# Moving the square and the normalising pass of two layer norms from VectorE to ScalarE in an attention and FFN kernel

### What does this kernel compute?

```python
# x: (32, 2048, 1024) float32; 16 heads of 64
def attn(x):
    nx = (x - mu) * rsqrt(var + EPS) * gamma + beta
    q, k, v = nx @ Wq.T + bq, nx @ Wk.T + bk, nx @ Wv.T + bv
    q, k = softmax(q, axis=-1), softmax(k, axis=-1)       # inside a head
    attention = einsum('bnhd,bnhl->bhdl', k, v)
    y = einsum('bnhd,bhdl->bnhl', q, attention)
    return x @ Wh.T + bh + y

def ffn(x):                                  # W1, W2 quantized to -1, 0, 1
    h = relu(einsum('bsd,fd->bsf', x, Wq1) + b1)          # 4096 wide
    return einsum('bsf,df->bsd', h, Wq2) + b2

x = layernorm(x + attn(x))                   # first changed place
x = layernorm(x + ffn(x))                    # second changed place
```

### What does the change do?

At both places the sum of squares (with the accumulator into `c_s2`) and the pass that writes the normalised tile (scale and bias by row) become ScalarE activations, Square and Identity. The residual add with its row sum and the small one-column operations stay on VectorE, the square root stays on ScalarE.

```diff
@@ stage 2, emitB2
-            ev_2 = sd.op("vector", "scalar_tensor_tensor",
-                         out=AR[4 + y][:, :], in0=AR[y][:, :], scalar=1.0,
-                         in1=AR[y][:, :], op0=ALU.mult, op1=ALU.mult,
-                         accum_out=c_s2(y), waits=[ev_r1, evt], inc="v")
+            ev_2 = sd.op("scalar", "activation", out=AR[4 + y][:, :],
+                         in_=AR[y][:, :], func=AF.Square, accum_out=c_s2(y),
+                         waits=[ev_r1, evt, need(("s1", y))], inc="s")
             ev_bi = ln_finalize(y, ev_r1, ev_2, c_rs2(y), c_bi2(y))
             protect(("s1", y), ev_bi)
-            ev_x2 = sd.op("vector", "tensor_scalar", out=AR[4 + y][:, :],
-                          in0=AR[y][:, :], scalar1=c_rs2(y), scalar2=c_bi2(y),
-                          op0=ALU.mult, op1=ALU.add, waits=[ev_bi, ev_2], inc="v")
+            ev_x2 = sd.op("scalar", "activation", out=AR[4 + y][:, :],
+                          in_=AR[y][:, :], func=AF.Identity, scale=c_rs2(y),
+                          bias=c_bi2(y), waits=[ev_bi, ev_2], inc="s")
             protect(("ar", y), ev_x2)
@@ stage 3, epi
-                ev_2 = sd.op("vector", "scalar_tensor_tensor",
-                             out=AR[4 + y][:, :], in0=xs[:, :], scalar=1.0,
-                             in1=xs[:, :], op0=ALU.mult, op1=ALU.mult,
-                             accum_out=c_s2(y),
-                             waits=[ev_r2, need(("ar4", y))], inc="v")
+                ev_2 = sd.op("scalar", "activation", out=AR[4 + y][:, :],
+                             in_=xs[:, :], func=AF.Square, accum_out=c_s2(y),
+                             waits=[ev_r2, need(("ar4", y)),
+                                    need(("s1", y))], inc="s")
                 ev_bi = ln_finalize(y, ev_r2, ev_2, c_rs2(y), c_bi2(y))
                 protect(("s1", y), ev_bi)
                 protect(("ar4", y), ev_2)
-                ev_o = sd.op("vector", "tensor_scalar", out=AR[6 + sub][:, :],
-                             in0=xs[:, :], scalar1=c_rs2(y), scalar2=c_bi2(y),
-                             op0=ALU.mult, op1=ALU.add,
-                             waits=[ev_bi, need(("ar", 6 + sub))], inc="v")
+                ev_o = sd.op("scalar", "activation", out=AR[6 + sub][:, :],
+                             in_=xs[:, :], func=AF.Identity, scale=c_rs2(y),
+                             bias=c_bi2(y),
+                             waits=[ev_bi, need(("ar", 6 + sub))], inc="s")
```

### What did one profiled run look like?

How to read it: one execution, slowest core, us unless ns; L and a number is a source line. 1 busy time by engine, 2 the same in 40 slices (tenths; PEclk the granted TensorE clock), 3 DMA queues, 4 the chain that set the end, 5 groups by cost and what they waited for, 6 DMA issues and landing times.

```text
span 8650.1 us, 122108 instructions; the slowest of 8 cores (8644.2 to 8650.1 us)
## 1 busy us (share of the span) xinstructions
PE 7519.1 (87%) x46099; PEld 4290.4 (50%) x46099; DVE 2909.0 (34%) x4911; ACT 2108.2 (24%) x3709; POOL 110.1 (1%) x212
## 2 busy tenths in 40 slices
PE   2788888888899999999735999999999999999998
PEld 1333333333344444444323666666666666666665
DVE  6334343343344444444465211221122212221221
ACT  1233323333222222222100222222222222222222
POOL 0000000000000000000000000000000000000000
PEclk9999999999899999999856999999999999999999
DMA  1111111111011111111122000000000000000000
GB/s 59 52 35 35 35 35 35 35 35 35 23 35 35 35 35 35 35 34 31 44 85 66 20 11 20 20 20 11 20 20 20 14 17 20 20 16 16 20 21 11
DMA packets 74483, 259.66 MB, mean 30 GB/s; under 512 B 12303, under 2 KB 12455, under 8 KB 73902
## 3 DMA queue, kind: packets, MB, share of 16 engines
q1 hardware_dynamic: 45742, 151.12, 6.2%
q0 software_dynamic: 28160, 100.72, 3.2%
HBM read 184.67 MB, written 67.12 MB: 29 GB/s over the span
## 4 chain that ended last, share of the span: by engine, by line
PE 80%; DVE 13%; issue 3%; ACT 3%; DVEq 1%; DMA 0%; ACTq 0%; POOL 0%; POOLq 0%; SPq 0%
PE P_K L64 29%; PE P_V L64 28%; PE P_T L64 13%; DVE ar L64 6%; PE P_A L64 5%; PE P_SP L64 5%; DVE a L64 3%; DVE B L64 2%; ACT a L64 1%; DVE sm L64 1%; DVE AW L64 1%; ACT B L64 1%; DVEq L60 1%; DVEq L63 0%; ACT ar L64 0%
## 5 line engine op out<-in xcount | busy, mean ns | idle before, releaser
L64 DVE TENSOR_TENSOR B<-ar,B 128x256 bf16<-128x256 f32 (+1 forms) x1152 | 592.2, 514 | 2840.3 <-ACT B L64 2813.4
L64 PE MATMUL P_K<-AW,a 128*128 128x512 bf16 x6144 | 1475.4, 400 | 63.6 <-DVE a L64 63.6
L64 PE MATMUL P_V<-AW,a 128*128 128x512 bf16 x6144 | 1370.6, 379 | 0.0
L64 PE MATMUL P_T<-id,ar 128*128 128x128 f32 x3328 | 570.9, 317 | 674.4 <-DVE ar L64 456.6
L64 PE MATMUL P_K<-AW,B 128*128 128x512 bf16 x4096 | 1071.6, 385 | 77.1 <-DVE B L64 77.0
L64 PE MATMUL P_V<-AW,B 128*128 128x512 bf16 x4096 | 1072.0, 385 | 0.0
L64 PEld LDWEIGHTS P_K<-AW,a 128*128 128x128 bf16 x6144 | 607.6, 102 | 877.6 <-issue 275.9
L64 PE MATMUL P_T<-a,AW 128*128 128x256 bf16 x8192 | 972.7, 273 | 0.0
L64 PEld LDWEIGHTS P_V<-AW,a 128*128 128x128 bf16 x6144 | 580.3, 98 | 773.1 <-issue 108.6
L64 PEld LDWEIGHTS P_T<-a,AW 128*128 128x128 bf16 x8192 | 801.6, 98 | 188.3
L64 PEld LDWEIGHTS P_T<-id,ar 128*128 128x128 f32 x3328 | 432.5, 162 | 837.7 <-issue 831.1
(11 more groups left out here) (68 smaller groups left out, 3609.2 us busy)
## 6 DMA issues: line engine op xcount, KB each, us to landing
ar<-x SPq DMA_DIRECT2D x128, 512.0 KB, 4.1
ar<-W POOLq DMA_DIRECT2D x64, 512.0 KB, 3.9
x2scr<-ar POOLq DMA_DIRECT2D x64, 512.0 KB, 5.3
ar<-W SPq DMA_DIRECT2D x64, 512.0 KB, 3.7
ar<-x2scr SPq DMA_DIRECT2D x64, 512.0 KB, 3.8
out<-ar POOLq DMA_DIRECT2D x64, 512.0 KB, 4.5
ar<-Wk SPq DMA_DIRECT2D x8, 512.0 KB, 4.2
ar<-Wv SPq DMA_DIRECT2D x8, 512.0 KB, 3.7
```

The source lines that it names most:

```text
L64: ins = getattr(h, meth)(*args, **kw)
```

### How long did it take before?

| what | us |
|---|---|
| time, median of 3 runs (lowest to highest) | 9423.81 (8723.22 to 9613.54) |
| the profiled execution's own time | 8652.03 |
| its span on the slowest core | 8650.1 |
| busy PE, DVE, ACT in the span | 7519.1, 2909.0, 2108.2 |
| PE in the chain that ended last | 80% of the span |
| 1750 us of stage 2: PE, DVE, ACT busy | 1579.91, 792.66, 408.78 |
| 3940 us of stage 3: PE, DVE, ACT busy | 3758.03, 781.05, 990.35 |
| ACT_TABLE_LOAD: 253, mean of one | 1.283 |
| stage 3: Relu (128x256) on ACT, its bf16 copy on ACT, its low half on DVE, mean of one | 0.473, 0.404, 0.425 |

### Faster or slower?

Run time went down by 0.53%.

| | before | after |
|---|---|---|
| median of the runs (lowest to highest) | 9255.97 (8649.77 to 9873.19), 41 runs | 8884.42 (8598.98 to 9975.75), 39 runs |
| ratio to before | 1 | 0.9947, 95% interval 0.9923 to 0.9972 |
| span of core 1, profiled execution | 8650.1 | 8598.0 |

The gain is 0.53%, about 46 us of 8650 us.

What follows compares the result with a forecast made beforehand. TensorE was taken to bound both stages; net 0.8 us of its 3.23 us wait in stage 3, times 32 pairs, made about 25 us, taken off a level between 8652 and 8723 us: 8660 us, range 8590 to 8760.

Steps and rivals of the forecast that it cites:

- point of 8660 us: Whole kernel: forecast time, about 25 us (0.3%) off a level between 8652 and 8723 us; within 2% had chance 0.86.
- Nothing in stage 2: Stage 2: no gain expected, since the softmax product is done 2.4 us before TensorE comes to its transposes.
- The wait itself, 0.8 us per pair: Stage 3, start of each pair: TensorE's 3.23 us wait for the first relu's low half shrinks by net 0.8 us.
- the second add: Stage 3, VectorE: starts about 1.7 us sooner, as the first tile's normalising pass leaves VectorE.
- the second root: Stage 3, second tile's norm: its square root gains another 0.5 us.
- Identity ahead of the relu: Stage 3, ScalarE: second tile's Identity, about 1.06 us plus handovers, ahead of the first relu gives back about 1.4 us.
- 0.8 us times 32 pairs is the sum: Stage 3: net 0.8 us per pair, times 32 pairs, makes about 25 us, or 0.3%.
- the clock only as a way to be slower: TensorE: a lower granted clock once it idles less would make the kernel slower; no size or own chance given.
- The strongest way to the other side, table reloads: ScalarE: four loads of 1.28 us per pair would add 164 us, 8825 us, just under 2% slower; no own chance.
- The level: Whole kernel before the change: taken as between 8652 and 8723 us, from which the gain was subtracted.

### Why was the prediction off?

The main cause of the measured 0.53% is one wait in stage 3: TensorE waits at each of 32 pairs for the low half of the next pair's first relu. Where nothing ahead of it runs at half clock, the wait fell from 2.94 to 2.02 us, and the matmuls behind it came at half the granted clock in 14 of 28 pairs instead of 28 of 30. The prediction had the place and the first of these, and only half the size: 25 us, where the ratio gives about 46 us (interval 24 to 67). And as a time it forecast no gain at all: its point of 8660 us lies above the 8650 us that the kernel before takes.

- **Nothing in stage 2,** because the norm doesn't hold TensorE up there. Right in its outcome: 2493.5 us before, 2494.4 us after, between the same two bias matmuls.
- **The wait itself, 0.8 us per pair.** Right: 0.92 us at full clock. Over all pairs the head (from a pair's first transpose to its first matmul of the second FFN product, ahead of which the wait lies) became 0.78 us shorter. The parts of the 0.8 us hold too, read from one pair before and one after: the second add came 1.76 us sooner (predicted 1.7), the second root 0.6 us sooner behind it (predicted 0.5), and Identity ahead of the relu gave 1.4 us back (predicted 1.4). Moving the Square of stage 3 alone took the kernel to 0.9906 of its time. Moving the normalising pass alone, which stands as Identity ahead of the first relu on ScalarE, gave 1.0024. One duration inside these parts was off: Identity takes 1.24 us with row-wise scale and bias, and not the 1.06 us of an activation with constants. The Trainium skill says in "ScalarE: Activation LUTs", What ACT_TABLE_LOAD costs, that each per-partition operand adds about 93 ns; the trace agrees, with 0.18 us for two.
- **The step that failed: 0.8 us times 32 pairs is the sum.** It priced the wait as time only and put the clock behind it at nothing. TensorE's matmuls behind the wait ran mostly at 1.2 GHz in 28 of 30 pairs before (granted clock 0.58 from 6062.70 to 6066.00), which lengthened the rest of the pair, from there to the next pair's first transpose, from 104.2 to some 105.5 us or more. This charge stayed in only 14 of 28 pairs after: 0.72 us less per pair, nearly as large a term again as the 0.78 us of the head. That the charge hangs on what TensorE does ahead of the second FFN product was shown by filling the wait of the kernel before with ten useless matmuls: in all 30 pairs the clock behind the wait stayed full, the rest took 104.16 us, and the mean pair took 122.09 instead of 123.06 us with no engine's work made shorter. The prediction named the clock only as a way to be slower.
- **Why a shorter wait does it is shown in part.** A half-clock stretch also falls early in some pairs, on the first matmuls behind the transposes, and stretches them into the wait. With the long wait of before a late stretch followed in 7 of 9 such pairs, with the change in 5 of 19, with only the Square of stage 3 moved in 1 of 28, with only its normalising pass moved in 14 of 14. Without an early stretch the late one came in all 21 such pairs before and in all 9 after. So the wait of 2.02 us by itself spared no half-clock stretch; before and after the change alike one was spared only where an early stretch had taken up most of the wait. What was left of the wait doesn't decide it alone either: of seven pairs after the change with 0.34 us left, five had the late stretch and two had not. Why more pairs get an early stretch after the change is not shown. The Trainium skill says in "TensorE: Matmul & The Clock Gate", What's actually happening, that the default state is throttled and activity releases it, by a window that runs freely; the trace agrees in that the stretches wander from pair to pair: the same first sixteen matmuls of a pair took anything from 1.91 to 3.57 us.
- **The strongest way to the other side, table reloads.** It didn't come: 253 loads before and after, none in stage 3.
- **The level failed too.** The point of 8660 us took the gain off the middle of 8652 and 8723 us, the profiled and the lowest listed time of the kernel before. That kernel takes about 8650 us, and 0.9947 of it is 8604 us, as eight executions of the changed kernel show (8598.98 to 8605.15 us; the seven others behind the ratio took 8620.82 to 8671.05 us). So some 37 us of the distance to the point are the start and not the change, and some 20 us are the missing clock term.

### What carries over to other kernels?

Where TensorE waits once per iteration, read the granted clock behind the wait before pricing it: here 0.9 us off a wait of 2.9 us was worth 1.55 us per pair, and filling the wait with useless work was worth 1 us per pair. When work moves to another engine, look at what stands behind it in that engine's order: Square, which feeds the chain, paid on ScalarE. Identity, whose result only transfers wait for, cost time there because the next relu stood behind it. Moving the Square of stage 3 alone (0.9906, mean pair 120.48 us) beat the whole change (0.9947, 121.57 us).

### What did the runs show of the hardware?

- With 1.8 us of matmuls of one row (1*128) and 0.8 us of idle right ahead, the next matmuls ran at 0.51 of full clock, although TensorE counts as busy in the trace during the former. With the same ones 2.2 us earlier, full-size matmuls with zero weights in between and 0.67 us of idle, they ran at 1.00.
- A half-clock stretch cost next to nothing where it fell ahead of a wait that was long enough: with the Square of stage 3 moved alone, a pair's first sixteen matmuls took 3.51 us instead of 1.91 us, and its head took 15.83 us, against 15.81 us in a pair without such a stretch in its head.
- One pair's half-clock stretch behind the wait cost 1.3 to 1.7 us of some 123 us before the change (rests of 105.46 to 105.84 us against 104.16 us); in three of 28 such pairs the rest was 106.8 to 107.1 us.
